# Three VectorE scalars as broadcast tensors, and the pooling scores and a second layer in another order on TensorE

**Profiler page.** One profiled execution on the slowest core, in us unless ns is written; L12 is line 12 of the kernel. 1 busy time (PEld: TensorE's weight loads), 2 busy tenths in 40 slices (PEclk: granted clock), 3 DMA queues, 4 the chain that ended last, 5 costly groups with the idle time before them and its releaser, 6 DMA issues.

```text
span 121.1 us, 2472 instructions
## 1 busy us (share of the span) xinstructions
PE 106.1 (88%) x842; PEld 82.5 (68%) x842; DVE 67.6 (56%) x209; ACT 76.4 (63%) x185; POOL 44.2 (37%) x58
## 2 busy tenths in 40 slices
PE   5976899686999989996998978988899999999990
PEld 5964666534666665664565546667799999999980
DVE  5022566977498998587555985759464151112121
ACT  2102579855997537647674569954996777667730
POOL 2003006004935957070403079284640995100000
PEclk9999999999999999999999999999999999999998
DMA  3995989500000000000000000000000010010000
GB/s 70 390 411 168 315 381 479 218 0 5 0 5 5 0 0 0 5 0 0 5 0 0 0 0 3 8 0 0 0 30 0 30 35 0 30 33 0 30 30 30
DMA packets 3083, 8.22 MB, mean 68 GB/s; under 512 B 256, under 2 KB 2304, under 8 KB 2944
## 3 DMA queue, kind: packets, MB, share of 16 engines
q1 hardware_dynamic: 1872, 6.96, 15.0%
q10 hardware_dynamic: 1200, 1.13, 2.9%
HBM read 7.36 MB, written 0.72 MB: 67 GB/s over the span
## 4 chain that ended last, share of the span: by engine, by line
PE 56%; ACT 18%; DVE 11%; DMA 5%; issue 4%; POOL 4%; DVEq 0%
PE ps L1083 56%; DMA patch_in<-patches 5%; DVE q_pair L801 2%; ACT hid_slots L632 2%; DVE score_bias L902 2%; ACT qk_sum L621 1%; POOL s_all L418 1%; DVE score_neg_max L898 1%; POOL s_all L420 1%; ACT L686 1%; ACT L678 1%; DVE k_seq L808 1%; POOL k_dec L395 1%; ACT q_seq L504 1%; ACT sq L611 1%
## 5 line engine op out<-in xcount | busy, mean ns | idle before, releaser
L455 POOL COPY w_slots<-expert_w 128x1029 f32 x8 | 8.5, 1094 | 10.0 <-issue 5.6
L1083 PE MATMUL ps<-hid_slots,w_slots 128*128 128x177 f32 x64 | 11.1, 315 | 0.9 <-ACT hid_slots L632 0.9
L418 POOL TENSOR_SCALAR_AFFINE_SELECT s_all<-s_all 128x256 f32<-128x256 f32 x16 | 7.0, 459 | 12.3 <-ACT s_all L580 12.3
L1083 PEld LDWEIGHTS ps<-hid_slots,w_slots 128*128 128x128 f32 x64 | 9.9, 190 | 2.0 <-issue 1.1
L1083 PE MATMUL ps<-sq,prm 128*128 128x354 f32 (+2 forms) x24 | 9.9, 495 | 1.3 <-ACT sq L607 0.7
L632 ACT ACTIVATE hid_slots<-ps,w_slots 128x177 f32<-128x177 f32 x32 | 10.4, 418 | 1.0 <-PE ps L1083 1.0
L1083 PE MATMUL ps<-k_sum,w_slots 128*128 128x177 f32 x64 | 10.8, 315 | 0.0
L1047 DVE SCALAR_TENSOR_TENSOR rden<-eo_slots,gate_all,acc_sb 128x177 f32<-128x177 f32 x8 | 3.9, 485 | 11.4 <-ACT eo_slots L693 11.4
L1083 PE MATMUL ps<-q_pair,k_dec 32*128 32x98 f32 (+1 forms) x128 | 8.6, 380 | 1.8 <-ACT sq L599 1.2
L1083 PEld LDWEIGHTS ps<-k_sum,w_slots 128*128 128x128 f32 x64 | 9.9, 190 | 0.3
L580 ACT ACTIVATE s_all<-ps 128x904 f32<-128x904 f32 x8 | 7.4, 922 | 4.1 <-PE ps L1083 4.1
(11 more groups left out here) (142 smaller groups left out, 245.6 us busy)
## 6 DMA issues: line engine op xcount, KB each, us to landing
expert_w<-experts SPq DMA_DIRECT2D x1, 4116.0 KB, 12.4
out<-rden SPq DMA_DIRECT2D x8, 88.5 KB, 1.7
prm<-params SPq DMA_DIRECT2D x1, 645.0 KB, 8.7
patch_in<-patches ACTq DMA_DIRECT2D x1, 588.0 KB, 5.6
patch_in<-patches SPq DMA_DIRECT2D x1, 588.0 KB, 7.2
h<-text ACTq DMA_DIRECT2D x2, 256.0 KB, 10.0
patch_w<-w_patch SPq DMA_DIRECT2D x1, 384.0 KB, 5.4
prm<-params SPq DMA_DIRECT2D x1, 351.5 KB, 6.1
```

Source lines behind the costliest of these rows:

```text
L418: nc.gpsimd.affine_select(low[:, j], low[:, j], [[0, 2], [1, LO]], ALU.is_ge, 0.0, base=0, channel_multiplier=-1).then_inc(late_masked, 1)
L455: nc.gpsimd.tensor_copy(w_fix[u % 8], expert_w[:, bass.ds(e, 1), :].rearrange("p a n -> p (a n)"))\
L1083: return nc.tensor.matmul(*args, **kw)
```

**Timings so far.**

| what | value |
|---|---|
| time, median of 3 runs | 123.34 us (123.27 to 123.41) |
| profiled execution | 122.99 us, span 121.1 us |
| TensorE busy | 106.1 us, 88% of the span |
| VectorE, ScalarE, GpSimd busy | 67.6, 76.4, 44.2 us |
| chain that ended last | TensorE 56%, ScalarE 18%, VectorE 11% |
| of it, `score_bias` (L902) | 1.8% of the span |
| last uninterrupted piece of TensorE in the chain | 31.09 us from 86.85 us |
| the gate product of L934, four of them | 0.199 us least, 0.216 median, 1.540 most |
| the combining product of L1047 when GpSimd is idle | 0.40 us |

**Reference program.**

```python
xn = _layernorm(h)                             # (8, 177, 128)
scores = xn @ attn_w + attn_b                  # pooling scores
aw = softmax(scores, axis=1)
pooled = sum(xn * aw, axis=1)
gates = softmax(pooled @ gate_w + gate_b)      # 8 experts
_, idx = top_k(gates, 2)                       # two experts for each element
g = gates * mask; g = g / (sum(g) + 1e-9)
h1 = gelu(xn @ w1[e] + b1[e])                  # first layer, 128 -> 512
eo = gelu(h1 @ w2[e] + b2[e])                  # second layer, 512 -> 128
out = h + sum(eo * g)
```

**Patch.** The pooling bias on VectorE is made by a scalar_tensor_tensor whose second tensor is the pooling constant, broadcast. Three tensor_scalar operations on the gates become tensor_tensor operations on a broadcast column. VectorE shifts the third group's scores ahead of `keep_gates(1)` instead of behind it. TensorE issues the third group's pooling scores ahead of the first second layer `down(0)`, and the second unit's second layer in two halves, one ahead of and one behind the fourth group's pooling scores.

```diff
-                dve.tensor_scalar(score_bias[:, two], score_neg_max[:, two], P("pool_b"), P("pool_b"), ALU.subtract,
-                                  ALU.add).then_inc(score_bias_ready, 1)
+                dve.scalar_tensor_tensor(out=score_bias[:, two], in0=score_neg_max[:, two], scalar=P("pool_b"),
+                                         in1=P("pool_b").to_broadcast([128, PER]), op0=ALU.subtract,
+                                         op1=ALU.add).then_inc(score_bias_ready, 1)
...
-                    dve.tensor_scalar(gl[:, g, 3, :], gl[:, g, 2, :], gl[:, g, 1, 2:3], None, ALU.mult)\
+                    dve.tensor_tensor(gl[:, g, 3, :], gl[:, g, 2, :], gl[:, g, 1, 2:3].to_broadcast([PER, EXPERTS]),
+                                      ALU.mult).then_inc(gate_step[g], 1)
...
-                    dve.tensor_scalar(gate_cat[:, g, 0, :], gl[:, g, 4, 0:TOP], gl[:, g, 1, 4:5], None, ALU.mult)\
+                    dve.tensor_tensor(gate_cat[:, g, 0, :], gl[:, g, 4, 0:TOP],
+                                      gl[:, g, 1, 4:5].to_broadcast([PER, TOP]), ALU.mult)\
...
-                dve.tensor_scalar(gl[:, g, 4, :], gl[:, g, 0, :], gl[:, g, 1, 0:1], None, ALU.add)\
+                dve.tensor_tensor(gl[:, g, 4, :], gl[:, g, 0, :], gl[:, g, 1, 0:1].to_broadcast([PER, EXPERTS]),
+                                  ALU.add).then_inc(gates_shifted, 1)
...
             gate_top(1)
+            score_shifts(last - 1)
             keep_gates(1)
-            score_shifts(last - 1)
             normalize_h1(last)
...
-            def down(u):
+            def down(u, first=0, end=HID_CHUNKS):
...
-                for c in range(HID_CHUNKS):
+                for c in range(first, end):
...
-                product.then_inc(down_done, 1)
+                if end == HID_CHUNKS:
+                    product.then_inc(down_done, 1)
...
             center_h1(last)
-            pe.wait_ge(h1_normed, GROUPS - 1)
+            pool_scores(last - 1)
             down(0)
             variance_h1(last)
             spread_gates(1)
-            pool_scores(last - 1)
             up(2)
+            down(1, 0, 2)
             pool_scores(last)
-            down(1)
+            down(1, 2)
             up(3)
             gates(last - 1)
             gates(last)
```

More of the change, by code:

```diff
@@ L933, in gate_top @@
                     dve.wait_ge(gate_step[g], 1)
-                    dve.tensor_scalar(gl[:, g, 3, :], gl[:, g, 2, :], gl[:, g, 1, 2:3], None, ALU.mult)\
-                        .then_inc(gate_step[g], 1)
+                    dve.tensor_tensor(gl[:, g, 3, :], gl[:, g, 2, :], gl[:, g, 1, 2:3].to_broadcast([PER, EXPERTS]),
+                                      ALU.mult).then_inc(gate_step[g], 1)
                 for g in groups:
@@ L964, in shift_gates @@
                 dve.wait_ge(gate_shift_ready, g + 1)
-                dve.tensor_scalar(gl[:, g, 4, :], gl[:, g, 0, :], gl[:, g, 1, 0:1], None, ALU.add)\
-                    .then_inc(gates_shifted, 1)
+                dve.tensor_tensor(gl[:, g, 4, :], gl[:, g, 0, :], gl[:, g, 1, 0:1].to_broadcast([PER, EXPERTS]),
+                                  ALU.add).then_inc(gates_shifted, 1)
             def sum_gates(g):
```

**Outcome.** Run time went down by 0.9%.

The changed kernel takes 122.28 us (median of 16 runs, 121.68 to 124.98), the kernel before 123.06 us (median of 16, 122.38 to 124.01). The ratio is 0.991 with a 95% interval of 0.9883 to 0.9937: faster by 0.9%, which is 1.1 us (0.8 to 1.4). Five executions of the changed kernel, with a mean granted clock of 0.972 to 0.986 and 124.05 to 124.98 us, are left out of that ratio; the other eleven have a median of 121.98 us.

The account below looks back on a forecast made before the run. TensorE works without a break from 86.85 us, so only bringing that moment forward gains. A recovered wait of 0.37 us plus 0.15 us from shorter gate operations gives about 0.5 us: 122.8 us, range 122.1 to 123.3.

Parts of the forecast that it names:

- The broadcast forms wait for the copies like the old ones: VectorE's gate product and score bias: new forms, reading two SBUF tensors, also wait for GpSimd's copies; otherwise gain near 1.2 us.
- The bias reaches an earlier gap between the copies: Fourth group's scores start about 0.3 us earlier; bias falls to a gap near 82.6 us, exponents start about 0.6 us earlier.
- Not all of that arrives, because the gates hang on the last copy: VectorE's pooling products wait for the last copy, ending at 83.24 us or perhaps 0.1 later; gates at 84.89 hardly move.
- The strongest way to the other side: Experts' numbers come 0.7 us later, copies end near 84 us, pooled sums and gates follow: 123.7 us; chance of slower 0.11.
- The recovered wait: TensorE's second layer at 86.85 us waited 0.37 us for ScalarE; mainly this is recovered.
- The shorter gate operations: Gate operations ahead of the stretch before 86.85 us get shorter, bringing 0.15 us.
- The sum of the prediction: Total gain from the 0.37 us wait and 0.15 us of shorter gate operations: about 0.5 us, giving 122.8 us.

**Why the prediction was right in direction and too small in size.**

The main cause of the measured outcome is the new order on TensorE and VectorE. It lets the fourth group's score bias through between two weight copies instead of behind the last one, so that its exponents start 0.97 us earlier (9.47 us after the start of ScalarE's first table load for Gelu instead of 10.44), and a wait of TensorE for ScalarE's Gelu disappears. In the traces the work behind that wait starts 0.76 us earlier; 0.60 us of it is there with the old scalar forms (in a trace with four idle products in TensorE's waits). The measured gain is 0.9%, 1.1 us with an interval of 0.8 to 1.4; the 0.3 us between 0.76 and 1.1 are not assigned to anything. (The traced execution of the changed kernel was itself 0.30 us over the median of the eleven in the ratio; where that lies no trace shows.) That the order alone saves time is read from traces and spans: its time without idle products had a ratio of 1.0006 (0.9954 to 1.0058), which leaves it open, and with them it was 123.09 us against 122.99 before.

**The broadcast forms wait for the copies like the old ones: right.** The gate product took 1.54 us as a tensor_scalar and 1.53 us as a tensor_tensor, both ending with a GpSimd copy. The forms alone, in the old order, took 123.26 us against 123.16 before (ratio 1.0011, 0.9986 to 1.0036). The reductions and reciprocals of the same gates, with one tensor in, take 0.15 us under the same copy. The Trainium skill, page "SBUF — State Buffer", section "Who interferes with whom", says that a VectorE instruction with two SBUF inputs, as well as a tensor_scalar in a 2-port mode, contends with a GpSimd instruction that reads SBUF, and that the later one is blocked until the earlier one is done. The trace agrees that both forms wait, with 1.54 and 1.53 us. But the gate product, which started 0.5 us into one copy, ended only with the copy after it, while the bias, which started 0.25 us into a copy in the changed kernel, got through at that copy's end; why the two differ no run shows.

**The bias reaches an earlier gap between the copies: right, but the gap was misplaced.** It was forecast to give exponents 0.6 us earlier; it was 0.97. Counted from the first table load, the fourth group's scores started 0.70 us earlier (7.22 instead of 7.92 us), where 0.3 was forecast. That alone would not have mattered, as the bias then falls under the same copy; but two copies in 2.04 us from 81.20 us put the gap near 82.2 us, and the prediction put it near 82.6. The surplus had little effect on the time: in the changed kernel the third unit's Gelu ended at 86.01 us, 0.36 us before TensorE came to its second layer.

**Not all of that arrives, because the gates hang on the last copy: right.** The prediction said that the pooling products wait for the copies too and that the gates hardly move; the gates start 0.13 us earlier than before. Of the 0.97 us of the exponents 0.76 arrive. With the eighth unit's copy put behind the late exponents, one pooling product falls from 1.17 to 0.33 us, the gates come another 0.83 us earlier, and the work behind the wait starts 0.21 us earlier still, so that all of the 0.97 us arrives. The last copy was forecast to end perhaps 0.1 us later. It ended 0.20 us later (10.59 us after the first table load instead of 10.39), of which 0.17 us come from the bias that was let in ahead of it and only 0.03 from a later start. The strongest way to the other side, copies later by 0.7 us, did not occur.

**The recovered wait was sized at 0.37 us: this step failed.** The prediction took the idle time that the profile prints ahead of the third unit's second layer. What the wait cost is read from starts. Before, the first layers on either side of that second layer (86.85 us) were these:

```profile
85.02 1.47 PE L1083 MATMUL ps<-k_sum,q_pair 128*128 128x177 f32 x8
...
88.16 1.36 PE L1083 MATMUL ps<-k_sum,q_pair 128*128 128x177 f32 x8
```

The second layer started 1.83 us after the first layer ahead of it and the next first layer 1.31 us later; in the changed kernel (85.07, 86.37 and 87.58 us) these are 1.30 and 1.21 us. That is 0.63 us for a printed wait of 0.37. Of the difference 0.16 us is overlap: a row of products is listed as 1.47 us long, but the next row starts 1.30 us after its start when it doesn't have to wait. The other 0.10 us is the row behind the wait, which is listed as 1.47 us long with the wait and 1.37 without; why, no run shows. With the eighth copy moved the wait is back (0.36 us printed), and so are 1.82 and 1.31 us.

**The shorter gate operations were put at 0.15 us ahead of this stretch: wrong place.** Where no copy runs, the new forms are indeed shorter: 0.15 us instead of 0.22 for a gate product, 0.22 instead of 0.29 for a bias. But ahead of this stretch they bring nothing, because TensorE's variance product behind them waits for ScalarE's square: with the forms alone TensorE started the gates' products at 68.03 us instead of 68.14, but the square ended at 68.42 and the variance product started at 68.47, where before it started at 68.45. From the attention products ahead of it (65.04 and 65.07 us) to the first table load it is 7.81 us before and 7.80 with the forms alone. The forms bring 0.16 us at the gates, and only in the new order, which was not foreseen: there the score shift stands ahead of writing the experts' numbers, and with the old forms the copies begin 6.55 us after the first table load and the gates 12.07, with the new ones 6.40 and 11.91, against 6.37 and 12.04 in the kernel before. Against the kernel before that leaves 0.13 us at the gates; that this is near the 0.15 of the forecast is luck.

The sum of the prediction, 0.37 + 0.15, should have been 0.63 + 0.13 = 0.76. That mends 0.24 us of the some 0.6 us by which the forecast gain fell short of the measured 1.1; the rest is open. The split of the second unit's second layer, which the prediction did not price, is worth nothing: without it every start in the stretch is the same.

**What to carry to other kernels.**

Price a wait on a pipelined engine by start-to-start distances with and without it, not by the printed idle time: here 0.37 us of idle time cost 0.63 us. Two chains that meet on one engine cap each other; when one moves by 0.97 us, look at once which of the other's waits (here the gates behind the copies) takes over. And a VectorE operation that waited under a GpSimd copy here wasn't freed by another form that reads two tensors from SBUF (1.54 and 1.53 us); it was freed by asking earlier (the bias), or by moving the copy (1.17 to 0.33 us).

**What the runs showed of the hardware.**

The granted clock can fall right behind the waits that the new order opens. In the profile of the new order with the old forms, TensorE waited 1.45 and 0.60 us ahead of the gates. Stretches of that execution (us, then busy us of PE, PEld, DVE, ACT, POOL, granted clock, share and rate of the DMA):

```profile
82.00:84.00 2.00, 1.03 (x7) 0.76 (x6) 2.00 (x4) 1.14 (x5) 1.95 (x2) 1.00 0.00 0
84.00:86.00 2.00, 0.91 (x6) 0.76 (x7) 1.57 (x14) 1.99 (x5) 0.00 (x0) 0.81 0.00 0
86.00:88.00 2.00, 2.00 (x9) 2.00 (x8) 0.79 (x4) 2.00 (x9) 1.67 (x2) 0.50 0.00 0
88.00:90.00 2.00, 2.00 (x13) 2.00 (x12) 0.88 (x5) 1.64 (x6) 1.56 (x1) 0.84 0.14 41
```

TensorE was busy for about half of 82 to 86 us; from then to 88 us the granted clock was 0.50, the lower of its two levels (1.2 GHz), and the fifth unit's first layer took 2.73 us instead of 1.47:

```profile
85.41 2.73 PE L1083 MATMUL ps<-k_sum,q_pair 128*128 128x177 f32 x8
```

In the profile of the whole change, with waits of 1.28 and 0.60 us, the clock stayed at 1.00. The mean granted clock of an execution was 0.986 or less in five of 16 executions of the whole change, four of six of the order alone and one of six with the second layer not split (waits of 0.68 and 0.60 us ahead of the gates), in none of six with the eighth copy moved (0.66 and 0.38 us), none of six of the forms alone and none of eleven of the kernel before on the same chip as these runs of six. With idle products in the waits it was one of twelve for each of the two kernels, on another chip, where the kernel before had one of 23. That the longer waits raise the risk fits these counts, but the runs do not settle it.

The time beyond the span differed too. With four idle products in TensorE's waits its median was 2.68 us (order alone) and 2.75 us (whole change), 0.6 to 0.7 us more than the 2.06 us of the kernel before on the same chip. That the products are the cause is not shown, as neither kernel was run without them on that chip; the whole change without them had 1.90 us in the eleven executions of its ratio. The cause is open.
